# A two-layer graph attention kernel: a 128x1 memset on GpSimd, and a wait for it, ahead of each row gather

### Which function is being tuned?

```python
def rgat_conv(x, W, q, k, b, src, dst, etype, heads, out_ch, n_nodes):
    xr = jnp.einsum('nd,rdf->rnf', x, W)
    oi = xr[etype, dst]
    oj = xr[etype, src]
    qi = oi @ q
    kj = oj @ k
    alpha = jax.nn.leaky_relu(qi + kj, NEG_SLOPE)
    m = jax.ops.segment_max(alpha, dst, num_segments=n_nodes)
    e = jnp.exp(alpha - m[dst])
    z = jax.ops.segment_sum(e, dst, num_segments=n_nodes)
    a = e / (z[dst] + EPS)
    msg = (a[:, :, None] * oj.reshape(-1, heads, out_ch)).reshape(-1, heads * out_ch)
    out = jax.ops.segment_sum(msg, dst, num_segments=n_nodes)
    return out + b
...
h = rgat_conv(x, W1, q1, k1, b1, src, dst, edge_type, HEADS1, OUT1, n)
h = jax.nn.elu(h)
out = rgat_conv(h, W2, q2, k2, b2, src, dst, edge_type, HEADS2, OUT2, n)
...
x = _layernorm(x + out)
```

### What does the change do?

A helper on GpSimd writes zeros to one column of `small` (128x1, a column of its own), signals `pool_step` and waits for that signal. It is called for each of the 440 steps of both layers, between the wait for the slot and the gather.

```diff
+        c_rest = cols(1)
...
+            def rest():
+
+                link(nc.gpsimd.memset(small[:, c_rest], 0.0))
+
...
                 for st in range(STEPS):
                     pool.wait_ge(s["step_done"], st + 1)
+                    rest()
                     nc.gpsimd.indirect_dma_start(
                         ring[:, st % GS, 0:ROWW[l]], None, xrtab[l],
                         bass.IndirectOffsetOnAxis(ap=row_idx[:, st:st + 1], axis=0)).then_inc(s["row_gathered"][st % GS], 16)
```

### What does the profiler show before the change?

How to read it: one execution, slowest core, us unless ns; L and a number is a source line. 1 busy time by engine, 2 the same in 40 slices (tenths; PEclk the granted TensorE clock), 3 DMA queues, 4 the chain that set the end, 5 groups by cost and what they waited for, 6 DMA issues and landing times.

```text
span 2597.7 us, 44125 instructions
## 1 busy us (share of the span) xinstructions
PE 2532.3 (97%) x10491; PEld 1763.1 (68%) x10491; DVE 1042.2 (40%) x2079; ACT 1113.8 (43%) x3115; POOL 1725.8 (66%) x1799
## 2 busy tenths in 40 slices
PE   8999999999989999999988999999998999999998
PEld 8855555555579999999976555555554555555554
DVE  6722402222378888888885010000002233322332
ACT  1111111111159999999964111111111566666564
POOL 1077777777757777767735777777761677777775
PEclk8899999999989999999989999999999999999999
DMA  7642333333259899999843433222222999999997
GB/s 260 199 97 75 78 117 85 77 82 83 76 187 319 310 322 309 324 314 319 301 155 95 113 84 86 66 66 67 66 65 87 324 320 323 324 322 332 319 338 251
DMA packets 162756, 502.37 MB, mean 193 GB/s; under 512 B 59110, under 2 KB 59517, under 8 KB 162176
## 3 DMA queue, kind: packets, MB, share of 16 engines
q0 software_dynamic: 99824, 354.55, 41.3%
q1 hardware_dynamic: 54449, 143.21, 17.1%
q10 hardware_dynamic: 8396, 3.49, 0.6%
HBM read 421.49 MB, written 79.56 MB: 193 GB/s over the span
## 4 chain that ended last, share of the span: by engine, by line
PE 95%; DMA 2%; DVE 2%; issue 1%; ACT 1%; ACTq 0%; DVEq 0%; POOL 0%; SPq 0%; POOLq 0%
PE banks L687 44%; PE banks L800 22%; PE banks L823 11%; PE banks L819 11%; PE banks L535 2%; PE banks L545 1%; PE banks L588 1%; DMA ring<-xr_table,row_idx 1%; PE banks L708 1%; PE banks L528 0%; DMA big<-in_W_turned 0%; ACT ring L871 0%; DMA qkw<-in_L_gnn_k 0%; DVE big L1515 0%; PE banks L566 0%
## 5 line engine op out<-in xcount | busy, mean ns | idle before, releaser
L687 PE MATMUL banks<-work 128*125 128x384 f32 x3600 | 1173.2, 486 | 1.4 <-DVEq L1389 1.3
L1210 POOL DMA_INDIRECT ring<-xr_table,row_idx x880 | 834.1, 948 | 365.5 <-PE banks L800 135.5
L687 PEld LDWEIGHTS banks<-work 128*125 128x125 f32 x3600 | 672.6, 188 | 473.5 <-issue 2.3
L1187 POOL DMA_INDIRECT big<-k_table,row_idx x830 | 800.9, 965 | 256.2 <-issue 244.9
L962 ACT COPY ring<-banks 125x384 f32<-125x384 f32 x300 | 143.5, 479 | 1045.7 <-PE banks L687 1033.2
L800 PE MATMUL banks<-ring,work 128*125 128x193 f32 x3520 | 580.6, 327 | 5.4 <-ACT work L992 5.4
L800 PEld LDWEIGHTS banks<-ring,work 128*125 128x125 f32 x3520 | 580.3, 188 | 5.7 <-issue 5.7
L992 ACT ACTIVATE work<-work,wE 128x125 f32<-128x125 f32 x1760 | 548.4, 388 | 37.7 <-DVE work L1538 26.3
L1553 DVE TENSOR_TENSOR big<-big,banks 125x772 f32 x440 | 421.8, 959 | 70.7 <-PE banks L800 52.9
L819 PE MATMUL banks<-ring,work 128*125 128x384 f32 x880 | 358.5, 489 | 13.3 <-DMA ring<-xr_table,row_idx 12.9
L823 PE MATMUL banks<-ring,work 128*125 128x386 f32 x880 | 359.9, 491 | 0.0
(11 more groups left out here) (236 smaller groups left out, 933.5 us busy)
## 6 DMA issues: line engine op xcount, KB each, us to landing
xr_table<-ring SPq DMA_DIRECT2D x75, 337.8 KB
xr_table<-ring SPq DMA_DIRECT2D x75, 336.9 KB
ring<-xr_table,row_idx POOLq DMA_INDIRECT x880, 5.0
work<-in_L_gnn_W SPq DMA_DIRECT2D x36, 384.0 KB, 6.0
big<-k_table,row_idx POOLq DMA_INDIRECT x830, 2.4
work<-in_x_turned SPq DMA_DIRECT2D x25, 375.0 KB, 4.4
out<-work SPq DMA_DIRECT2D x25, 336.0 KB
big<-in_x_turned SPq DMA_DIRECT2D x20, 375.0 KB, 4.1
```

What stands on the lines that cost most here:

```text
L687: last = pe.matmul(bank[b][0:TN, 0:n_cols], xT_slot(k, TN)[:, c, :], w_cols(r, first, n_cols)[:, c, :], start=(c == 0), stop=(c == DC - 1))
L1187: nc.gpsimd.indirect_dma_start(k_at(l, st), None, ktab[l], bass.IndirectOffsetOnAxis(ap=row_idx[:, st:st + 1], axis=0)).then_inc(s["k_gath ...
L1210: nc.gpsimd.indirect_dma_start(ring[:, st % GS, 0:ROWW[l]], None, xrtab[l], bass.IndirectOffsetOnAxis(ap=row_idx[:, st:st + 1], axis=0)).t ...
```

### What were the times without the change?

| | before |
|---|---|
| median time, us (3 runs) | 2599.34 (2596.81 to 2603.86) |
| time of the profiled execution, us | 2599.34 |
| its span, us | 2597.7 |
| mean granted TensorE clock, share of full speed | 0.984 |
| TensorE busy, us | 2532.3 (97%) |
| GpSimd busy, us | 1725.8 (66%) |
| VectorE busy, us | 1042.2 (40%) |
| ScalarE busy, us | 1113.8 (43%) |

### Did it help?

Slower: a run takes 1.6% more time than it did.

The kernel took 2642.49 us in the median of 8 runs (2633.72 to 2645.72), against 2601.47 us before (8 runs, 2596.81 to 2604.37). The ratio is 1.0155, with a 95% interval from 1.0137 to 1.0172: 41 us slower. The forecast was 2700 us with a range from 2650 to 2790 us, so the direction was right, and the size was more than twice too large (99 us forecast, 41 us measured).

What follows compares the result with a forecast made beforehand. The prediction took TensorE to bound both aggregations, with GpSimd close behind. GpSimd at 1.41 us a step would add 43 + 46 = 89 us, giving 2688 us, about 2705 with 0.02 us for switching; forecast 2700 us, range 2650 to 2790.

Steps and rivals of the forecast that it cites:

- TensorE bounds the aggregations: Both aggregations: TensorE's matmuls leave next to no idle time and set the step, 1.313 us in layer 0, 1.305 in layer 1.
- GpSimd is 0.06 us a step behind it: Both aggregations: undisturbed gathers start 1.25 us apart, so GpSimd has only about 0.06 us to spare in each step.
- Its figure for layer 1: Layer 1 aggregation: TensorE's step read from gather starts, 400.7 us over 307 steps, 1.305 us.
- GpSimd takes over the pace and TensorE starves: Both aggregations: at 1.41 us a step GpSimd sets the pace and TensorE lacks rows, 43 + 46 = 89 us.
- If the 0.30 us stays whole: Between gathers on GpSimd: the unexplained idle time remains and memset with wait adds 0.16 us, making 1.41 us a step.
- The addition of 0.02 us: GpSimd, each step: estimated cost of leaving a gather for another kind of instruction and returning, taking 2688 to about 2705 us.
- The strongest way to the other side: Between gathers: memset and wait vanish in 0.30 us, step stays 1.31 us, time near 2600 us; chance within 0.3%: 0.14.
- the prediction's own sum: Both aggregations: 440 x (1.41 - 1.313) + 440 x (1.41 - 1.305) = 89 us, or 2688 us.

### Why was the prediction wrong?

**The main cause, shown.** In the two aggregations GpSimd makes one gather for each step of TensorE. The least distance from one gather's start to the next rose from 1.25 to 1.33 us, over TensorE's step of 1.31 us in layer 0 and 1.29 us in layer 1, so TensorE waits for rows: the two stretches grew from 580.2 to 594.8 us and from 581.2 to 606.2 us, 39.6 us together, of the 41 us between the medians (2601 and 2642 us). The forecast was 2700 us, in a range from 2650 to 2790 us, so the time came out below it. With the same 880 memsets but the wait for their signal moved behind the gather, the spacing was 1.25 us and the ratio to the kernel before 1.0009 (0.9988 to 1.0030). With the wait alone and no memset it was 1.0008 (0.9994 to 1.0022). With memset and wait at every second gather it was 1.0002 (0.9976 to 1.0029). A second linked memset at each gather took the spacing to 1.49 us and the kernel to 2775 us.

**Right: TensorE bounds the aggregations, and GpSimd is 0.06 us a step behind it.** The prediction read 1.31 us a step (1.313 and 1.305 us in the two layers) from the gathers' starts and 1.25 us from gathers that wait for nobody. Its figure for layer 1 is a mean that holds a few long steps; the common step there was 1.29 us, so the room was only 0.04 us. Halving the number of linked memsets (memset and wait for its signal) put GpSimd's common steps at 1.29 us in the mean and gave the time back; that confirms how narrow and how real this margin was.

**Right: GpSimd takes over the pace and TensorE starves.** In the profile after, 435 of the 440 gathers of each layer wait for the memset, and TensorE's idle time that ends with a gather's landing in layer 1 rose from 12.9 to 28.1 us.

**Wrong: "If the 0.30 us stays whole, GpSimd needs 1.25 + 0.16 = 1.41 us a step."** This is the step that failed. The prediction took the 0.30 us of idle time between gathers as something that the memset could only be put beside. It doesn't stay whole. The memset runs at its head, right when the gather before it ends: 0.11 us of memset and 0.27 us up to the gather, 0.38 us in all in place of 0.30. The term was 0.08 us, not 0.16, and a step 1.33 us, not 1.41. The 0.16 us itself was measured well, as the spacing of linked memsets: it is what a second linked memset at each gather cost, 1.49 us against 1.33 us. It was only not the price of the first one. The addition of 0.02 us for changing to another kind of instruction and back, which took the forecast from 2688 to about 2700 us, had no counterpart in the trace. By the Trainium skill, page "Perfetto Trace Analysis", section "GPSIMD Engine Instruction", GpSimd spans don't compose, and its instructions should be timed by start-to-start spacing. The trace agrees: a memset with a span of 0.11 us moved the spacing of the gathers by 0.08 us, and by nothing where its wait stood behind the gather.

**The strongest way to the other side was half true.** The prediction allowed that memset and wait might vanish in the 0.30 us between two gathers and leave the time near 2600 us. The memset does, when nobody waits for it; with the wait, 0.08 us stick out.

**A second term was missing.** With the right least spacing, the prediction's own sum would have been 440 x (1.33 - 1.313) + 440 x (1.33 - 1.305) = 7.5 + 11 = 18.5 us, less than half of the 41 us measured. The rest comes from irregular steps. Five times in each aggregation a gather starts 1.4 to 1.8 us after the memset, with nothing to wait for, and the spacing is 2.5 to 3.4 us. Such gaps were there before too, at the same gathers (spacings up to 2.8 us in layer 0), but GpSimd was the faster engine and caught up: 117 of its 439 spacings in layer 0 were 1.24 to 1.26 us. One such gap, ahead of the same gather of layer 1, before and after:

```profile
2154.54 0.94 POOL L1210 DMA_INDIRECT ring<-xr_table,row_idx  x1 [1.65 <-PE banks L823]
2155.79 0.95 POOL L1210 DMA_INDIRECT ring<-xr_table,row_idx  x1 [0.30 <-issue]
2157.04 0.95 POOL L1210 DMA_INDIRECT ring<-xr_table,row_idx  x1 [0.30 <-issue]
...
2181.08 0.11 POOL L1160 MEMSET small<- 128x1 f32 x1
2182.97 1.07 POOL L1216 DMA_INDIRECT ring<-xr_table,row_idx  x1 [1.78 <-issue]
2184.05 0.11 POOL L1160 MEMSET small<- 128x1 f32 x1
2184.43 0.95 POOL L1216 DMA_INDIRECT ring<-xr_table,row_idx  x1 [0.27 <-POOL small L1160]
```

Now GpSimd never catches up, and each gap is lost time. Hence means of 1.354 and 1.377 us over a least spacing of 1.33 us, which is 11 us in layer 0 and 21 us in layer 1. Counted in the trace, the five gaps hold 7 us of it in each layer. Gathers and memsets that took longer than their usual 0.944 and 0.113 us hold 4 us in layer 0 and 10 us in layer 1, and the five memsets that waited for TensorE near the start of layer 1 hold 4 us. From these 32 us go some 6 us by which the means before, over all gathers, were above the 1.313 and 1.305 us of the sum. The means after less those before (1.315 and 1.316 us), times 439, give 17 + 27 = 44 us, somewhat over the 39.6 us of the matmuls.

So the two errors have opposite signs. A step 0.08 us too long made 89 us of what would have been 18.5, and the irregular steps, which the sum left out, brought back about 25 of it.

### What carries over to other kernels?

Two engines that hand over through a ring are bound by the slower mean pace, so before a helper engine gets more work in each step, take both start-to-start spacings: here 0.06 us of room out of 1.31 us was all there was (0.04 us in layer 1), 0.08 us more cost 1.6%, and 0.04 us more in the mean cost nothing that the medians show. Don't add an instruction's duration and its wait to a spacing that has idle time in it: work that is only queued may fit into that gap, while work that the next instruction waits for fits only in part, so put the wait where its signal is long there. And once the helper sets the pace, its hiccups, which a ring absorbs as long as it is the faster side, count in full as well.

### What did the runs show of the hardware?

The 0.30 us between two indirect gathers of GpSimd are not time in which the engine can't work: a queued 128x1 memset of 0.11 us ran inside them, and the spacing stayed at 1.25 us. What they consist of, none of the runs tells.

The late starts go by the number of gathers. In all six kernels and both layers, gathers 113, 219, 325 and 431 of the 440 (counted from 0) start after 1.0 to 3.0 us of idle time, that is at every 106th gather. This holds with nothing between the gathers, with one memset and with two, so it is not the number of GpSimd's instructions that brings them on. What the engine does in these gaps, no run shows.

GpSimd's work took longer beside two of VectorE's operations in layer 1. The timeline of the kernel after shows it, at the end of a node tile:

```profile
2112.31 0.72 DVE L1639 TENSOR_SCALAR work<-work,same,small 125x768 f32<-125x768 f32 x1
...
2112.65 0.41 POOL L1160 MEMSET small<- 128x1 f32 x1
...
2112.95 0.94 DVE L1609 TENSOR_TENSOR big<-big,brow 125x768 f32<-125x768 f32 x1
...
2113.33 1.38 POOL L1216 DMA_INDIRECT ring<-xr_table,row_idx  x1 [0.27 <-POOL small L1160]
```

The memset began while VectorE wrote a finished tile (2112.31 to 2113.03 us), took 0.41 us instead of 0.11 and ended at 2113.06 us, just behind VectorE's operation; the gather after it began inside an addition of two 125x768 tiles in SBUF and took 1.38 us instead of 0.94. Both recur. All nine memsets of layer 1 that took over 0.25 us ended 0.02 to 0.03 us after that VectorE operation. Every gather that began inside the addition, 21 in layer 1, ended 0.82 to 0.85 us after the addition did; ten of them took 1.37 to 1.39 us, nine of these behind a stretched memset. Where a gather began within 0.01 us of the addition, as 18 did in layer 1 of the kernel before, it took its usual 0.94 or 0.95 us, and the addition 0.98 to 1.00 us instead of 0.94, ending 0.04 to 0.05 us after the gather. The Trainium skill, page "SBUF — State Buffer", section "SBUF: two separate sides", describes a pair of ports that VectorE and GpSimd share, which an operation of a kind that uses the pair holds for its whole length while the other engine's waits. The memsets' ends right behind VectorE's operation agree with it.

Such stretched work was there with the wait moved behind the gather too, up to 1.74 us for one gather, and cost nothing that could be measured, since GpSimd had room. After the change it is the larger part of why layer 1 lost 25.0 us and layer 0 14.6 us: longer gathers and memsets hold 10 us against 4 us there. That is counted in the one trace; no kernel without the overlap was run.
